# One-hots of source bits as fp8 bytes in 32-bit words, and keys that cross DRAM once

**Trace summary.** One profiled execution on the slowest core, in us unless ns is written; L12 is line 12 of the kernel. 1 busy time (PEld: TensorE's weight loads), 2 busy tenths in 40 slices (PEclk: granted clock), 3 DMA queues, 4 the chain that ended last, 5 costly groups with the idle time before them and its releaser, 6 DMA issues.

```text
span 493.0 us, 19935 instructions
## 1 busy us (share of the span) xinstructions
PE 472.0 (96%) x8037; PEld 442.7 (90%) x8037; DVE 422.6 (86%) x1081; ACT 248.9 (50%) x701; POOL 152.5 (31%) x380
## 2 busy tenths in 40 slices
PE   5789999899999999999999999999999999999996
PEld 5678888688887788999999999999999999999996
DVE  6999999799999777888888888887888888888885
ACT  1399999699999795433433343333111111111111
POOL 3532433143536410354445445442111111111110
PEclk9999999899999899999999999999999999999999
DMA  3329312031302000001101111110000100020010
GB/s 71 95 56 150 78 38 62 19 78 29 74 8 63 1 3 7 4 13 25 29 19 30 25 29 23 25 25 3 3 3 3 46 3 3 1 46 3 3 29 20
DMA packets 38008, 15.31 MB, mean 31 GB/s; under 512 B 34240, under 2 KB 36592, under 8 KB 37917
## 3 DMA queue, kind: packets, MB, share of 16 engines
q1 hardware_dynamic: 36527, 11.88, 12.3%
q0 software_dynamic: 672, 2.01, 1.5%
q10 hardware_dynamic: 718, 0.16, 0.2%
HBM read 6.28 MB, written 4.19 MB: 21 GB/s over the span
## 4 chain that ended last, share of the span: by engine, by line
PE 66%; DMA 10%; DVE 10%; SPq 8%; issue 4%; ACT 1%; DVEq 0%; ACTq 0%
PE diff L1144 33%; PE iota_bank L1144 16%; PE slab L1047 6%; DVE los L761 5%; SPq L459 3%; DMA mixed<-rows_table 3%; PE diff L1029 3%; DMA p_table<-p_rows_sb 2%; SPq L461 2%; PE diff L1100 2%; DMA work<-mixed 2%; DMA rows_table<-rows 2%; DMA los<-in_dst_dram 1%; SPq L466 1%; PE diff L1096 1%
## 5 line engine op out<-in xcount | busy, mean ns | idle before, releaser
L761 DVE TENSOR_TENSOR los<-mixed,iota_bank 128x5120 bf16<-128x5120 bf16 x49 | 137.4, 2811 | 9.8 <-PE slab L1047 9.6
L1047 PEld LDWEIGHTS slab<-hots,los 128*128 128x128 bf16 x2352 | 117.7, 98 | 13.6 <-issue 0.5
L1047 PE MATMUL slab<-hots,los 128*128 128x98 fp8e5 x2352 | 123.2, 209 | 0.0
L1195 ACT ACTIVATE hots<-diff 128x784 f16<-128x784 f32 x147 | 118.6, 851 | 9.0 <-PE diff L1029 8.8
L1144 PE MATMUL diff<-late,mixed 128*128 128x128 f16 x1567 | 99.7, 219 | 0.0
L1144 PEld LDWEIGHTS diff<-late,mixed 128*128 128x128 fp8e4 x1567 | 94.5, 99 | 0.4
L635 POOL TENSOR_TENSOR work<-work,h 128x64 f32<-128x64 f32 x97 | 31.1, 321 | 203.7 <-DVE work L896 203.7
L1144 PE MATMUL diff<-los,mixed 128*128 128x129 f16 x1470 | 90.1, 220 | 0.0
L1144 PEld LDWEIGHTS diff<-los,mixed 128*128 128x128 fp8e4 x1470 | 84.7, 98 | 0.0
L1029 PE MATMUL diff<-select,mixed 80*128 80x392 f16 x294 | 66.7, 335 | 7.5 <-DMA mixed<-rows_table 5.2
L807 DVE TENSOR_SCALAR mixed<-words 128x400 int32<-128x400 int32 x192 | 64.1, 374 | 0.0
(11 more groups left out here) (196 smaller groups left out, 534.0 us busy)
## 6 DMA issues: line engine op xcount, KB each, us to landing
x_sb<-in_x_dram SPq DMA_DIRECT2D x4, 384.0 KB
rows_table<-rows SPq DMA_DIRECT2D x6, 252.0 KB, 2.6
mixed<-rows_table SPq DMA_DIRECT2D x18, 84.0 KB, 2.9
out_dram<-x_sb SPq DMA_DIRECT2D x8, 128.0 KB
los<-in_dst_dram SPq DMA_DIRECT2D x1, 750.0 KB
p_table<-p_rows_sb SPq DMA_DIRECT2D x24, 28.0 KB
work<-mixed SPq DMA_TRANSPOSE x40, 2.3
p_table<-p_rows_sb SPq DMA_DIRECT2D x24, 7.0 KB
```

What stands on the lines that cost most here:

```text
L761: nc.vector.tensor_tensor(out=los[:, b % LOS_RING].rearrange("e s (v t) -> e s v t", t=2), in0=key, in1=val, op=ALU.is_equal).then_inc(los ...
L1047: ins = nc.tensor.matmul(to, los[:, u // 2 % LOS_RING, u % 2 * ULOWS + low], pairs, start=(step == 0), stop=(step == USTEPS - 1), skip_gro ...
L1195: nc.scalar.activation(bass.AP(to.tensor, to.offset, [to.ap[0], [step, 2], [STEPS * HPITCH, 8], [1, BLOCKS]]), diff[m % 2][:, :, 0:HALF].r ...
```

**Timings so far.**

| | before |
|---|---|
| median of 3 runs | 489.85 us |
| span of the profiled execution | 493.0 us |
| busy PE / VectorE / ScalarE / GpSimd | 472.0 / 422.6 / 248.9 / 152.5 us |
| first stage, 50 to 75 us: PE / VectorE / ScalarE busy of 25.00 | 25.00 / 24.97 / 25.00 us |
| the same, 75 to 100 us | 22.54 / 22.04 / 21.20 us, granted clock 0.93 |
| the same, 150 to 175 us | 23.22 / 21.15 / 21.98 us, granted clock 0.93 |

**Reference program.**

```python
def conv(x, W1, W2):
    norm = rsqrt(deg_out[src] * deg_in[dst])
    h_src, h_dst = x[src], x[dst]
    msg = (h_src @ W1 + h_src * h_dst @ W2) * norm[:, None]
    return x @ W1 + segment_sum(msg, dst)

h = maximum(layernorm(x), 0.0)
h = relu(conv(h, W1_1, W2_1))
return x + conv(h, W1_2, W2_2)
```

**Change tried.** The one-hots are written as fp8, in two passes. The first compares bits 0, 1, 4, 5 and 6 of each low part with 32 values: 1,280 numbers a block, bf16. The second multiplies each result by a 32-bit word that holds the fp8 byte 1.0 in the place that bits 2 and 3 name; so each result becomes four bytes. A new step per tile (`make_keys`) makes the two kinds of keys on VectorE from one copy of the low parts. The low parts are taken by a mask, not by a multiplication, and are written to DRAM once, not twice: four transfers a tile where there were eight. The ring of one-hots has four places in the same memory. The products read the fp8 ring; their number and shapes stay.

```diff
-LOS_RING = 3
+LOS_RING = 4
...
             def save_p(t):
                 sp.wait_ge(p_saved, t + 1)
                 if t > 1:
                     sp.wait_ge(keys_in, 16 * (t - 1))
                 for k in range(2):
-                    mine = p_rows[k:ROWS:2]
-                    for copy in range(2):
-                        sp.dma_start(ptab[:, k:k + 4:3, copy],
-                                     mine.rearrange("i (j e) -> i j e", j=STEPS)[:, 0:STEPS:2]).then_inc(p_out, 16)
-                        sp.dma_start(ptab[:, 2, copy, 64 * k:64 * k + 64],
-                                     mine[:, 128 + 64 * k:192 + 64 * k]).then_inc(p_out, 16)
+                    mine = p_ints[k:ROWS:2]
+                    sp.dma_start(pairs_tab[:, k:k + 4:3],
+                                 mine.rearrange("i (j e) -> i j e", j=STEPS)[:, 0:STEPS:2]).then_inc(p_out, 16)
+                    sp.dma_start(pairs_tab[:, 2, 64 * k:64 * k + 64],
+                                 mine[:, 128 + 64 * k:192 + 64 * k]).then_inc(p_out, 16)
...
             def turn_keys(t):
-                sp.wait_ge(p_out, 16 * 8 * t)
-                sp.dma_start_transpose(keys[:, t * UPT * ULOWS:(t + 1) * UPT * ULOWS, :].rearrange("e s d -> e (s d)").unsqueeze(1),
-                                       ptab.rearrange("i s d e -> (i s d) e")).then_inc(keys_in, 16)
+                sp.wait_ge(p_out, 16 * 4 * t)
+                if t == 1:
+                    sp.wait_ge(pad_out, 16)
+                sp.wait_ge(keys_made, t)
+                sp.dma_start_transpose(raw_keys.unsqueeze(1), ptab).then_inc(keys_in, 16)
...
-                nc.vector.scalar_tensor_tensor(p_wide, q_wide, -128.0, fine_wide[t][0], ALU.mult, ALU.add).then_inc(p_saved, 1)
+                nc.vector.tensor_scalar(p_ints_wide, fine_low[t], 127, None, ALU.bitwise_and).then_inc(p_saved, 1)
...
+            def make_keys(t):
+                if t == 0:
                     dve.wait_ge(keys_ready, 1)
                 else:
-                    dve.wait_ge(keys_in, 16 * (b // PER_TILE))
+                    dve.wait_ge(keys_in, 16 * t)
+                raw = raw_keys[:, 0:TILE_LOWS]
+                nc.vector.tensor_scalar(keys[:, t * TILE_LOWS:(t + 1) * TILE_LOWS, :],
+                                        raw.unsqueeze(2).to_broadcast([128, TILE_LOWS, 2]), 0x73, None, ALU.bitwise_and)
+                v(nc.vector.tensor_scalar(quarter, raw, 12, None, ALU.bitwise_and))
+                nc.vector.tensor_scalar(lanes[t % 2].bitcast(I32), quarter, float(1 << 24), 132.75 * 2.0 ** 23, ALU.mult,
+                                        ALU.add).then_inc(keys_made, 1)
+
+            def match_quads(b):
+                steps = slice(b * LSTEPS, (b + 1) * LSTEPS)
+                if b % PER_TILE == 0:
+                    make_keys(b // PER_TILE)
+                    dve.wait_ge(keys_made, b // PER_TILE + 1)
+                if b > 2:
+                    dve.wait_ge(los_ready, b - 2)
+                key = keys[:, steps, :].unsqueeze(2).to_broadcast([128, LSTEPS, QUADS // 2, 2])
+                val = (iota_ps.rearrange("e (v t) -> e v t", t=2).unsqueeze(1)
+                       .to_broadcast([128, LSTEPS, QUADS // 2, 2]))
+                nc.vector.tensor_tensor(out=matches[b % 3].rearrange("e (s v t) -> e s v t", t=2, s=LSTEPS),
+                                        in0=key, in1=val, op=ALU.is_equal).then_inc(match_ready, 1)
+
+            def low_hots(b):
                 if b >= LOS_RING:
                     dve.wait_ge(slab_ready, 2 * (b - LOS_RING + 1))
-                key = keys[:, steps, :].unsqueeze(2).to_broadcast([128, LSTEPS, 64, 2])
-                val = (iota_ps.rearrange("e (v t) -> e v t", t=2).unsqueeze(1)
-                       .to_broadcast([128, LSTEPS, 64, 2]))
-                nc.vector.tensor_tensor(out=los[:, b % LOS_RING].rearrange("e s (v t) -> e s v t", t=2),
-                                        in0=key, in1=val, op=ALU.is_equal).then_inc(los_ready, 1)
+                dve.wait_ge(match_ready, b + 1)
+                tile, j = divmod(b, PER_TILE)
+                lane = lanes[tile % 2][:, j * LSTEPS:(j + 1) * LSTEPS].unsqueeze(2).to_broadcast([128, LSTEPS, QUADS])
+                nc.vector.tensor_tensor(out=low_words[b % LOS_RING], in0=matches[b % 3].rearrange("e (s v) -> e s v", v=QUADS),
+                                        in1=lane, op=ALU.mult).then_inc(los_ready, 1)
...
+            match_quads(0)
             for b in range(BLOCKS):
+                if b + 1 < BLOCKS:
+                    match_quads(b + 1)
                 low_hots(b)
...
-                    ins = nc.tensor.matmul(to, los[:, u // 2 % LOS_RING, u % 2 * ULOWS + low], pairs,
+                    ins = nc.tensor.matmul(to, lows[u // 2 % LOS_RING][:, u % 2 * ULOWS + low], pairs,
                                            start=(step == 0), stop=(step == USTEPS - 1), skip_group_check=True)
```

More of the change, by code:

```diff
@@ L66 @@
 UPT = 2 * PER_TILE
+TILE_LOWS = PER_TILE * LSTEPS
+RAW_LOWS = 288
+QUADS = 32
 KEYLEN = BLOCKS * LSTEPS * 2
@@ L126, in sem @@
         return c.enter_context(nc.semaphore(name))
-    ptab = nc.dram_tensor("p_table", [PER_TILE * WORDS // 2, 5, 2, 128], BF16, kind="Internal").ap()
+    ptab = nc.dram_tensor("p_table", [RAW_LOWS, 128], U16, kind="Internal").ap()
+    pairs_tab = ptab[0:TILE_LOWS].rearrange("(i s) e -> i s e", s=5)
     rtab = nc.dram_tensor("rows_table", [ROWS, 3, WIDE], FP16, kind="Internal").ap()
@@ L137, in fast_path @@
     late = sb("late", [128, Q * 128], FP16)
-    los = sb("los", [128, LOS_RING, LSTEPS, 128], BF16)
+    los = sb("los", [128, 3, LSTEPS, 128], BF16)
     hots = sb("hots", [128, HOT_RING, USTEPS, HPITCH], FP16)
@@ L164, in fast_path @@
     identb = sb("identb", [128, 128], BF16)
-    iota_p = sb("iota_p", [128, 128], BF16)
+    iota_p = sb("iota_p", [128, QUADS], BF16)
     onesb = sb("onesb", [128, 1], BF16)
@@ L209, in fast_path @@
     scaled = los_flat[:, 128 * 64:128 * 64 + 2 * BLOCKS * D].bitcast(FP32).rearrange("p (q f) -> p q f", f=D)
-    keys = mixed[:, 0:KEYLEN].rearrange("p (s t) -> p s t", t=2)
+    keys = mixed[:, 0:KEYLEN].bitcast(U16).rearrange("p (s t) -> p s t", t=2)
+    low_words = [los_flat[:, i * LSTEPS * 64:(i + 1) * LSTEPS * 64].bitcast(I32).rearrange("p (s v) -> p s v", v=QUADS) for i in range(LOS_RING)]
+    lows = [los_flat[:, i * LSTEPS * 64:(i + 1) * LSTEPS * 64].bitcast(FP8).rearrange("p (s c) -> p s c", c=128) for i in range(LOS_RING)]
+    matches = [los_flat[:, (LOS_RING * 64 + i * QUADS) * LSTEPS:(LOS_RING * 64 + (i + 1) * QUADS) * LSTEPS] for i in range(3)]
     stack = mixed[:, KEYLEN:KEYLEN + STACKLEN].bitcast(FP16).rearrange("p (a j e) -> p a j e", a=2, j=PER_TILE)
@@ L215, in fast_path @@
     tile_words = [home.bitcast(I32).rearrange("p (q c) -> p q c", c=32) for home in tile_homes]
+    p_ints = p_rows[:].bitcast(U16)
     q_i = work[0:ROWS, 0:WIDE]
     place = work[0:ROWS, 2 * WIDE:3 * WIDE].bitcast(FP32)
+    raw_keys = work[:, 3 * WIDE:3 * WIDE + RAW_LOWS // 2].bitcast(U16)
+    quarter = work[:, WIDE:WIDE + TILE_LOWS // 2].bitcast(U16)
+    pad = work[0:RAW_LOWS - TILE_LOWS, 3 * WIDE + RAW_LOWS // 2:3 * WIDE + RAW_LOWS // 2 + 64].bitcast(U16)
     fine_wide = [[bass.AP(fine[t].tensor, fine[t].offset + k * SPAN, [fine[t].ap[0], [128, 2], [1, 192]])
                   for k in range(2)] for t in range(TILES)]
-    q_wide, place_wide, p_wide = (a.rearrange("p (a e) -> p a e", a=2) for a in (q_i, place, p_rows[:]))
+    q_wide, place_wide, p_wide, p_ints_wide = (a.rearrange("p (a e) -> p a e", a=2) for a in (q_i, place, p_rows[:], p_ints))
+    fine_low = []
+    for t in range(TILES):
+        half_words = fine[t][:, 0].bitcast(U16)
+        fine_low.append(bass.AP(half_words.tensor, half_words.offset, [half_words.ap[0], [256, 2], [2, 192]]))
     shared = rows[:, 0, 128:256].rearrange("p (a e) -> p a e", a=2)
@@ L248, in fast_path @@
                diff[0][0:ROWS, 1, 0:WINDOW].unsqueeze(1)]
-    iota_pairs = iota_bank[:, 0:64]
+    iota_pairs = iota_bank[:, 0:QUADS // 2]
+    lanes = [iota_bank[:, 64:64 + TILE_LOWS], turn_t[:, 0:TILE_LOWS]]
     iota_ps = iota_pairs.bitcast(BF16)
@@ L287, in fast_path @@
     keys_ready = sem("keys_ready")
+    pad_zeroed = sem("pad_zeroed")
+    pad_out = sem("pad_out")
+    keys_made = sem("keys_made")
+    match_ready = sem("match_ready")
     los_ready = sem("los_ready")
@@ L436, in _ @@
             sp.wait_ge(dst_in, 32)
+            sp.wait_ge(pad_zeroed, 1)
+            sp.dma_start(ptab[TILE_LOWS:RAW_LOWS], pad).then_inc(pad_out, 16)
             for layer in range(2):
@@ L517, in _ @@
                            allow_small_or_imprecise_dtypes=True).then_inc(consts, 1)
-            nc.gpsimd.iota(iota_p[:], [[1, 4], [4, 32]], base=0, channel_multiplier=0,
+            nc.gpsimd.iota(iota_p[:], [[1, 4], [16, 8]], base=0, channel_multiplier=0,
                            allow_small_or_imprecise_dtypes=True).then_inc(consts, 1)
@@ L664, in _ @@
```

(20 more changed lines are left out.)

**Outcome.** Run time went down by 0.92%.

The changed kernel takes 485.61 us (median of 4, 485.56 to 486.06); the kernel before, in the same comparison, 490.15 us (median of 4, 488.74 to 490.82). The ratio is 0.9908, 95% interval 0.9886 to 0.9931: 4.5 us faster.

What follows compares the result with a forecast made beforehand. The first stage was held bound by the ScalarE and TensorE loop, 3.16 us a block, plus TensorE's waits for rows. Ending these saves 5.2 + 3 = 8 us, so the stage ends near 180 us, not 188: 482 us, range 477 to 487.

Steps and rivals of the forecast that it cites:

- That a cheaper VectorE alone buys little, because a block keeps its pace: First stage: three engines are full at once; without VectorE a block still takes 3.16 us, the ScalarE and TensorE loop.
- VectorE's work: 2.3 us for the passes and 1.2 us of keys a tile: VectorE, first stage: passes of 0.70 and 1.6 us plus new keys, about 2.5 us a block against 2.81.
- The feared mode: Both VectorE passes slow at 1.6 us from mixed types; 3.7 us a block, about 510 us; slower in all 0.08.
- That the shorter queue and the earlier start each exceed the longest wait, so that the waits go: Next tile's preparation: 3.4 us a tile saved, start up to 3.2 us earlier; both exceed TensorE's longest wait, 2.5 us.
- the 3.4 us forecast: Queue that prepares the next tile: four transfers fewer, of about 0.85 us each, save 3.4 us a tile.
- the fourth ring place, 3.2 us: Ring of one-hots: four places let the next tile's low parts start up to a block, 3.2 us, earlier.
- That this is worth 5.2 + 3 = 8 us: First stage: ending TensorE's four waits for target rows saves 5.2 us, plus 3 us of clock lost with them.
- The estimate of 3 us for the clock: Two slices with TensorE's long waits: granted clock of 0.93 there makes the waits cost an estimated 3 us more together.

Runs made afterwards that it cites:

- the later comparison: Kernel before, unchanged, timed beside the four follow-up kernels that carry parts of the change: 491.56 us (median of 19, 489.46 to 497.71).

**Why the prediction was right, with one term too large and one step wrong.**

The main cause: before the change, TensorE stood still at the start of two to four of the six later tiles until the target rows of that tile had come through DRAM, 3.4 to 5.2 us in all in three traces. After it, there is no such wait. The first stage ended at 183.6, 184.4 and 188.1 us in three executions of the kernel before, and ends at 179.0 us now; the layers behind take 304.7 us as they did. The two ordinary executions lose 4.6 and 5.4 us on the changed kernel there, and the timed runs differ by 4.5 us. The forecast of 482 us was still 3.6 us too low, and only its wide range held the 485.6.

*That a cheaper VectorE alone buys little, because a block keeps its pace.* The pace was right, the conclusion wrong. A block takes 3.16 us as it did, with TensorE and ScalarE busy 25.00 of 25.00 us, while VectorE fell to 16 to 24 us. With the old one-hots kept and only the keys' path changed, VectorE was 24.93 of 25.00 us busy, and the kernel took 486.4 us, the same gain. But with the old eight transfers and the old ring of three, where little but the cheaper passes was left, the kernel took 487.4 us, a ratio of 0.9897 against 0.9908 for the whole change. Cheaper passes don't shorten a block; they let VectorE reach the next tile's low parts sooner, and that was enough to end the waits in the trace.

*VectorE's work: 2.3 us for the passes and 1.2 us of keys a tile.* Right in the sum: 0.81 + 1.48 = 2.29 us, and 0.57 + 0.23 + 0.45 = 1.25 us. The parts were forecast as 0.70 and 1.6 us, and their errors cancel by luck. The feared mode, 1.6 us for both passes, did not occur: the comparison of 16-bit integers with bf16 ran at 0.63 ns a number, the multiplication into 32-bit words at 1.16. The Trainium skill, "VectorE: DVE Perf Modes", section "What auto-detection actually checks", lets an operation of two tensors do two numbers a cycle if every tensor is 16-bit with step 1 or -1; by that rule the first pass is fast and the second is not, and this trace agrees.

*That the shorter queue and the earlier start each exceed the longest wait, so that the waits go.* Right, and so they don't add. From the low parts to the transposition the queue took 5.0 to 6.7 us instead of 8.8 to 11.2: more than the 3.4 us forecast. With the change's VectorE, its low parts started 7.0 us earlier (86.77 against 93.81 us, two kernels without waits); the forecast had only the fourth ring place, 3.2 us, and the rest comes from the cheaper passes. With the shorter queue alone the kernel took 486.4 us; with the old eight transfers but the new passes and ring, 487.7; with the ring back at three as well, 487.4; all without a wait for rows in their traces, and with ratios within each other's intervals. Only with eight transfers, a ring of three and about VectorE's old cost together did the waits return: 4.2 us, and a first stage to 184.05 us. Two remedies had been built for one wait, and behind it stands the loop of TensorE and ScalarE. The fourth ring place alone was not run.

Both together do buy slack. From the landing of a tile's rows to their first use, in the third to seventh tile, the whole change has 4.1 to 5.9 us, the shorter queue alone 0.8 to 3.3, and the cheaper passes with eight transfers and a ring of three 0.3 to 2.1. The four runs of the whole change lie between 485.6 and 486.1 us, while the kernels with a part of it had single runs of 489.8 to 490.1. Whether TensorE waited in those isn't shown, as they were not traced.

*That this is worth 5.2 + 3 = 8 us.* This term failed: 4.5 us. Its mechanism was right, its size came from one execution. That trace had waits of 2.46 and 1.78 us, behind each of which TensorE ran at the lower granted clock: a group of 24 products took 2.01 and 1.96 us instead of 1.08. The estimate of 3 us for the clock suits that execution, whose first stage is 9.2 us longer than the changed kernel's. The two other traces of the same kernel have waits of at most 2.0 us, 3.4 and 4.3 us in all, and a granted clock of 1.00 behind them. The page of the profile gave notice: its span of 493.0 us was above all three timed runs (488.74 to 490.45), while the span of the changed kernel's traced run, 483.7, is 1.9 us below its time of 485.56, and those of the two other traces are 1.9 and 1.8 us below theirs. By that measure the execution was about 5 us longer than the median; taking this off the 8 leaves 3 us, nearer to 4.5. Such executions recur: two runs of the kernel before in the later comparison took 495.4 and 496.8 us, at mean granted clocks of 0.991 and 0.986, where its seven shortest, up to 490.4 us, had 0.996 to 0.999.

The path to the rows varies within one trace: the same rows' transfer landed 2.5 to 4.1 us after its issue. That such landings make the difference between executions is argued, not shown. The Trainium skill, "DMA: Bandwidth & Descriptors", section "Latency and other measured facts", gives 0.2 us for an access to HBM on average and 2 us at high load; no run here separates that share from the rest of the landing.

**What to carry to other kernels.**

Before a wait in a trace is priced, compare the traced execution's span with the timed runs: if it is longer, part of its waits, and of the clock lost behind them, is that execution's, and the kernel should be traced again. The usual distance from span to time has to be known for the kernel: it was 1.7 to 2.0 us for all kernels here but one, which had 3.9 to 4.7. And where two parts of a change both shorten the way to the same wait, the wait is gained once: find what sets the pace behind it (here 3.16 us a block of ScalarE and TensorE), and let that, not the engine that got cheaper, bound the gain. An engine that doesn't set the pace can still end a wait, by starting earlier what the wait is for.

**What was not expected of the hardware.**

The granted clock fell to 0.50, the lower of its two levels (1.2 and 2.4 GHz), behind stands of 2.46 and 1.78 us in one execution, and stayed at 1.00 behind one of 2.00 us in another of the same program and one of 2.25 us in a kernel like it. So the length of a stand alone doesn't tell whether the clock falls. Where it fell, a group of 24 products took 2.0 us instead of 1.08. Transposes by DMA in the layers, identical in all kernels, landed in 2.3 to 2.4 us at the median, and the slowest of each trace after 4.1 to 4.5 us. In six of eight traces TensorE stood for none of them, in one it stood 2.0 us, and in one 4.2 us, with no change to that code.
